# Eight array tiles for the conditioning, a sixth table place and an interleaved last tile in an eight-core AdaLN, attention and FFN kernel

## The chip, the cores and the metric

The kernel runs on the 8 cores of one Trainium2 chip. The batch of 128 sequences is shared out, 16 to a core, and every core reads the whole of the weights. No core talks to another. The metric is the device time in microseconds of the slowest core.

Each core has TensorE (PE, matrix products; its weight loads are shown apart as PEld), VectorE (DVE), ScalarE (ACT), GpSimd (POOL) and SyncE (SP), which here only issues transfers. Each engine works through its own list in order, and the lists are tied together by semaphores.

## The reference

```python
x = x + attn(cond(x, session, lens, channels), w_attn, w_proj, adapter_wte, gating)   # x: 128 x 32 x 512
x = x + ffn(lora(x, weight, adapter_ids), weight, bias, scales)

def cond(x, ...):                      # each sequence: 32 channels by 512 places
    h = gelu(einsum('bct,bch->bht', x * cmask, W_sess[session]) + b_sess[session])    # 32 -> 64
    return (einsum('bht,hs->bst', h, W2) + b2) * tmask                                # 64 -> 32
def attn(a, ...):                      # 32 heads of 16, rotary, causal over 32 tokens,
    ...                                # plus a softmax over 10 adapter tokens, times gating
    return y @ w_proj.T
def lora(x, weight, ids):  return einsum('bsi,boi->bso', x, weight[ids])              # one of 8 tables of 512 x 512
def ffn(x, ...):
    xq = round(x / in_scale) * in_scale
    return round((xq @ (w * w_scale).T + bias) / out_scale)
```

## The kernel before

The 16 sequences of a core are 4 tiles (t = 0 to 3) of 4 sequences, so a tile has 128 rows of 32 tokens each and 512 columns. PSUM has 8 banks of 128 x 512; their names are B_Q, B_K, B_V, B_S (two), B_MIX, B_Y and B_Z.

**Conditioning** of a tile has six steps. `hidden(t)` (L281) multiplies the rows of x by weights that were chosen for their session; `activate(t)` (ACT, L613) is the GELU; `condition(t)` (L298) multiplies by W2; `a_out(t)` (DVE, L784) adds b2 and masks; `turn_a(t)` (L313) transposes; `at_high(t)` (ACT, L617) and `at_low(t)` (DVE, L789) split the result into a high and a low part. A product of full precision is then made of three fp32r products: high by high, high by low, low by high.

The session weights are chosen by products as well. DVE writes a selection matrix (L752), PE multiplies it by the weights of all sessions (L526), and DVE spreads the result into a block-diagonal matrix (L766), so `hidden` is two products of 64 rows, each for two sequences, of 512 columns; `condition` is two products of 128 rows.

**Queries and keys** of a tile (`queries_keys`, L323, 24 products) need the qkv weight. It comes in four chunks by SP's queue (L245), in which the tiles of x (L242) lie between the chunks; `wq_high` (ACT, L601) and `wq_low` (DVE, L776) split each chunk, and the first tile's products follow them chunk by chunk. Behind it, the value third of the weight comes in one transfer (L256).

For tile 0 the rotation follows (`rope`, DVE, L829 to L835), `turn` (L387), the copies and spreading of q and k (L630, L633, L638, L840), `scores` (L399, L406), softmax, `attend` (L436), `turn_values` (L446, L450) and `project` (L465). The keys and values of the adapter tokens are made once: `prefix` (L360, into B_Z), a copy (L794), `turn_prefix` (L375, L377) and the DVE function `prefix` (L801, L805).

**Adapter tables** of 1 MB, one for each sequence, are fetched by POOL (L1022) into 5 places, and the last four into places of their own (`late`). Table n has the place n modulo 5. PE reads the tables of a tile in `adapt(t)` (L489). The order of the lists is written out by hand: in the main loop, from t = 1, a tile's attention is interleaved with the LoRA and feed-forward (`feed_forward`, L513) of the tile before it. After `y2_done` of tile t-1, POOL fetches the next four (then three) tables.

**The last tile** is worked in two halves of its columns, one after the other within each step: project, turn_x, adapt, turn_q, feed_forward, and then four DVE operations on each half (`finish_last`, L936 to L939).

## Time and profile before

| | |
|---|---|
| median of 3 runs | 139.46 us (138.47 to 144.48) |
| the profiled execution | 139.1 us |
| its span, from the first to the last instruction, on core 2 | 136.9 us |
| spans of the other cores | 131.3 to 136.8 us |
| PE busy on core 2 | 123.4 us (90%) |
| DVE, ACT, POOL busy on core 2 | 86.0, 54.9, 46.8 us |
| moved by DMA on core 2 | 25.22 MB, mean 184 GB/s |

The profiled execution took 139.1 us of which the slowest core's span is 136.9. So 2.2 us lie outside the span. PE is busy nine tenths of the span, and a time can be read as PE's work plus the places where PE waits.

### The profile page before, as it was taken

The page shows a single profiled execution, that of the slowest core. Times are in us where ns is not written, and L with a number is a line of the kernel's source. Part 1 is how long each engine was busy: PE and PEld are TensorE (multiplying, and loading weights), DVE is VectorE, ACT ScalarE, POOL GpSimd, SP SyncE. Part 2 cuts the span into 40 slices and gives each one's busy share as a digit, 9 for nine tenths or more (in the row PEclk, how much of TensorE's full clock was granted, in tenths as well). Part 3 has the DMA queues.
Part 4 walks back from the last instruction along what each step waited for, and adds up shares of the span by engine and source line. Part 5 has one row for each costly group of instructions (what it writes and reads, how often), then busy time and mean ns, then how long its engine had stood idle before and what let it go on. Part 6 is the DMA issues. An engine that isn't in the chain of part 4 may idle for free.

```text
span 136.9 us, 2937 instructions; the slowest of 8 cores (131.3 to 136.9 us)
## 1 busy us (share of the span) xinstructions
PE 123.4 (90%) x1227; PEld 85.8 (63%) x1227; DVE 86.0 (63%) x163; ACT 54.9 (40%) x89; POOL 46.8 (34%) x44
## 2 busy tenths in 40 slices
PE   6993899998999969999999999999999888799980
PEld 2630375544885757887398688837887536696570
DVE  2750774889949982887995398735437835243373
ACT  0270480599813667320729114071811662204100
POOL 7493005067697700002427600480881020021000
PEclk9999599999999999999999999999999999999999
DMA  2787980999999940000006999599799997001002
GB/s 38 239 212 228 316 298 12 274 193 338 274 381 362 311 178 5 5 0 0 0 5 194 314 287 335 184 280 268 204 290 273 306 386 213 5 5 51 28 5 77
DMA packets 8093, 25.22 MB, mean 184 GB/s; under 512 B 2440, under 2 KB 2832, under 8 KB 6032
## 3 DMA queue, kind: packets, MB, share of 16 engines
q0 software_dynamic: 2304, 16.78, 39.9%
q1 hardware_dynamic: 4736, 8.19, 19.1%
q10 hardware_dynamic: 1040, 0.06, 0.5%
q8 instruction: 10, 0.16, 0.5%
q14 instruction: 3, 0.02, 0.0%
HBM read 23.98 MB, written 1.05 MB: 183 GB/s over the span
## 4 chain that ended last, share of the span: by engine, by line
PE 69%; DMA 9%; DVE 6%; issue 5%; POOL 5%; ACT 3%; DVEq 0%; ACTq 0%; POOLq 0%
PE ps L323 21%; PE ps L489 11%; DMA s_lora<-in_w_lora,s_lora_rows 9%; PE ps L465 6%; PE ps L513 5%; PE ps L281 3%; PE ps L520 3%; PE ps L446 2%; PE ps L406 2%; PE ps L298 2%; PE ps L436 2%; POOL s_wp_lo L1018 2%; PE ps L425 2%; PE ps L415 2%; PE ps L526 2%
## 5 line engine op out<-in xcount | busy, mean ns | idle before, releaser
L1022 POOL DMA_INDIRECT s_lora<-in_w_lora,s_lora_rows x12 | 12.1, 1008 | 21.4 <-DMA s_lora<-in_w_qkv 10.2
L624 ACT ACTIVATE s_vbd<-ps 32x512 f32<-32x512 f32 x14 | 8.5, 606 | 15.7 <-PE ps L323 15.5
L323 PE MATMUL ps<-s_wqk_hi,s_ath 128*128 128x512 f32 x32 | 13.3, 415 | 0.0
L323 PE MATMUL ps<-s_wqk_lo,s_ath 128*128 128x512 f32 x32 | 12.6, 395 | 0.0
L323 PE MATMUL ps<-s_wqk_hi,s_atl 128*128 128x512 f32 x32 | 12.6, 395 | 0.0
L489 PE MATMUL ps<-s_lora,s_work 128*32 128x512 f32 x96 | 10.9, 595 | 1.3 <-DMA s_lora<-in_w_lora,s_lora_rows 1.3
L1006 POOL TENSOR_TENSOR s_pa<-s_pa,s_sma 128x320 f32<-128x320 f32 x4 | 3.5, 872 | 22.5 <-DVE s_sma L876 22.4
L323 PEld LDWEIGHTS ps<-s_wqk_hi,s_ath 128*128 128x128 f32 x32 | 6.1, 191 | 4.3 <-issue 3.1
L905 DVE TENSOR_TENSOR s_x<-s_x,ps 128x512 f32<-128x512 f32 (+1 forms) x5 | 2.9, 580 | 8.3 <-PE ps L465 8.3
L829 DVE TENSOR_TENSOR s_kbd<-ps,s_cst 128x512 f32<-128x512 f32 x8 | 5.2, 687 | 4.7 <-PE ps L323 4.7
L489 PEld LDWEIGHTS ps<-s_lora,s_work 128*32 128x32 f32 x96 | 3.0, 109 | 7.7 <-issue 7.7
L1022 POOL DMA_INDIRECT s_late<-in_w_lora,s_lora_rows x4 | 3.8, 942 | 10.3 <-PE ps L323 9.4
L323 PEld LDWEIGHTS ps<-s_wqk_hi,s_atl 128*128 128x128 f32 x32 | 6.0, 188 | 1.4
L323 PEld LDWEIGHTS ps<-s_wqk_lo,s_ath 128*128 128x128 f32 x32 | 6.1, 192 | 1.2
L1014 POOL TENSOR_TENSOR s_wv_lo<-s_lora,s_wv_hi 128x512 fp32r<-128x512 f32 x4 | 5.0, 1274 | 4.9 <-ACT s_wv_hi L605 4.9
L323 PE MATMUL ps<-s_wv_hi,s_ath 128*128 128x512 f32 x16 | 6.5, 407 | 0.0
L652 ACT ACTIVATE s_paT<-ps 80x512 f32<-80x512 f32 x4 | 2.4, 594 | 10.3 <-PE ps L425 10.3
L617 ACT ACTIVATE s_ath<-ps 128x512 fp32r<-128x512 f32 x4 | 2.4, 593 | 10.0 <-PE ps L313 10.0
L1010 POOL TENSOR_TENSOR s_o_even<-s_o_even,s_bi 128x512 f32<-128x512 f32 x2 | 2.6, 1288 | 11.1 <-DVE s_o_even L923 11.1
L882 DVE STREAM_TRANSPOSE s_pT<-s_pr 128x512 f32<-128x512 f32 x8 | 5.5, 701 | 1.3 <-ACT s_pr L643 1.3
L323 PE MATMUL ps<-s_wv_lo,s_ath 128*128 128x512 f32 x16 | 6.3, 396 | 0.0
L323 PE MATMUL ps<-s_wv_hi,s_atl 128*128 128x512 f32 x16 | 6.3, 395 | 0.0
(153 smaller groups left out, 300.3 us busy)
## 6 DMA issues: line engine op xcount, KB each, us to landing
s_lora<-in_w_qkv SPq DMA_DIRECT2D x4, 512.0 KB, 9.3
s_x<-in_x SPq DMA_DIRECT2D x4, 256.0 KB, 10.8
s_lora<-in_w_qkv SPq DMA_DIRECT2D x1, 1024.0 KB, 14.7
s_wp_raw<-in_w_proj SPq DMA_DIRECT2D x1, 1024.0 KB, 7.2
s_wf_raw<-in_w_ffn SPq DMA_DIRECT2D x1, 1024.0 KB
out_rows<-s_o_even SPq DMA_DIRECT2D x2, 256.0 KB
s_ws<-in_w_scale SPq DMA_DIRECT2D x1, 256.0 KB, 16.8
s_bi<-in_bias SPq DMA_DIRECT2D x1, 256.0 KB, 24.6
```

What stands on the lines that cost most here:

```text
L281: m = pe.matmul(ps[:, B_H[t][j], :], wbd[r, t, :, :].rearrange("p a h -> p (a h)"), x1[r, t, :], start=True, stop=True)
L323: m = pe.matmul(ps[:, third, :], (ath, atl)[a][:, t, c, :], w, start=(c == 0 and n == 0), stop=(c == KC - 1 and n == 2))
L465: m = pe.matmul(ps[:, PROJ[k], columns(t, k)], (yh, yl)[a][:, c, :], wp[b][:, c, columns(t, k)], start=(n == 0 and c == 0), stop=(n == 2 a ...
L489: m = pe.matmul(ps[rows_of(b), Y2[k], to], work[:, c * P + TOK * b:c * P + TOK * (b + 1)], table(BPT * t + b)[:, c * CH + to.start:c * CH ...
L513: m = pe.matmul(ps[:, Z[k], to], (qh, ql)[a][:, c, :], wf[b][:, c, to], start=(n == 0 and c == 0), stop=(n == 2 and c == KC - 1), skip_gro ...
L520: pe.matmul(ps[:, B_V, :], warm[:, 0:P], warm[:, :], start=True, stop=True)
L624: m = act.activation(vbd[r, :, b, 0:HD], ps[r, B_V, :].rearrange("p (h d) -> p h d", d=HD), ACT.Copy)
L829: dve.tensor_tensor(heads(rot)[:, :, :, lo:lo + half], heads(ps[:, B_Q:B_K + 1, :])[:, :, :, hi:hi + half], table("sin")[:, :, :, lo:lo + ...
L882: dve.transpose(pT[:, k, :, :].rearrange("p h q -> p (h q)"), pr[:, k, :, :].rearrange("p h q -> p (h q)")).then_inc(S["tr_done"], 1)
L1006: pool.tensor_tensor(pa[:, :, :], pa[:, :, :], sma[:, :].unsqueeze(2).broadcast_to([P, HEADS, AD]), ALU.mult).then_inc(S["norma_done"], 1)
L1014: pool.tensor_tensor(wv[1][:, c, :], wq_raw[:, c, 2 * CH:], wv[0][:, c, :].bitcast(F32), ALU.subtract).then_inc(S["v_low"], 1)
L1022: pool.indirect_dma_start(table(n), None, lora_src, bass.IndirectOffsetOnAxis(ap=lora_rows[:, n:n + 1].bitcast(U32), axis=0)).then_inc(arr ...
```

## The change

The conditioning works on one sequence at a time. PE's array can be split in tiles, each with rows and columns of its own, and products on different tiles can run beside one another. `hidden` is now eight products of 32 rows by 64 columns, for four sequences and two halves of the 512 places, and `condition` eight of 64 rows by 32. The block-diagonal matrices go. Their outputs are 256 wide in four banks, so tiles 2 and 3 (`hidden(2)`, `hidden(3)`) can lie side by side in the same banks.

```diff
+                for r in range(BPT):
+                    for h in range(2):
+                        m = pe.matmul(ps[HID * h:HID * (h + 1), B_H[t][r], to], wsel[rows_of(r), t, :], x1[rows_of(r), t, HALF * h:HALF * (h + 1)],
+                                      start=True, stop=True, skip_group_check=True)
...
-                for j in range(2):
-                    m = pe.matmul(ps[HID * j:HID * (j + 1), B_A[t], :], w2bd[:, :], g[t % 2][:, j, :], start=True, stop=True,
-                                  skip_group_check=True)
+                for r in range(BPT):
+                    for h in range(2):
+                        m = pe.matmul(ps[rows_of(r), B_A[t][h], 0:HALF], w2x2[HID * h:HID * (h + 1), :], g[t % 2][HID * h:HID * (h + 1), r, :],
+                                      start=True, stop=True, skip_group_check=True)
...
-                for j in range(2):
-                    act.activation(g[t % 2][:, j, :], ps[:, B_H[t][j], :], ACT.Gelu, bias=hbias[:, j, t:t + 1]).then_inc(S["gelu_done"], 1)
+                for r in range(BPT):
+                    act.activation(g[t % 2][:, r, :], ps[:, B_H[t][r], of], ACT.Gelu,
+                                   bias=hbias[:, BPT * t + r:BPT * t + r + 1]).then_inc(S["gelu_done"], 1)
```

The small loads of ACT's queue become one each for b2 and W2, and b2 goes first. On SP's queue x of tile 3 goes ahead of the value third.

```diff
-            for a in range(2):
-                act.dma_start(w2bd[HID * a:HID * (a + 1), TOK * a:TOK * (a + 1)], w2).then_inc(w2_in, 16)
-            for b in range(BPT):
-                act.dma_start(b2col[rows_of(b), :], b2.rearrange("(p a) -> p a", a=1)).then_inc(b2_in, 16)
+            act.dma_start(b2col[:, :], b2.rearrange("(a p) -> a p", a=1).to_broadcast([BPT, TOK])).then_inc(b2_in, 16)
+            act.dma_start(w2x2[:, :], w2.rearrange("(a h) s -> a h s", a=1).to_broadcast([2, HID, TOK])).then_inc(w2_in, 16)
...
+            load_x(3)
             sp.dma_start(wq_raw[:, :, 2 * CH:], wq_src[:, :, 2 * CH:]).then_inc(wv_in, 16)
-            load_x(3)
```

The weights of tile 0 are selected, chosen and placed alone, and those of the other three tiles after `hidden(0)`. On PE, in the first stretch of the program (names: `s_qT` and `s_kT` hold the selection matrices at first, `s_wsess` the weights of all sessions), the rows of before are:

```order
L520 MATMUL ps<-s_warm 128x512 x9
L526 MATMUL ps<-s_wsess,s_qT 128x64 x4
L533 MATMUL ps<-s_onehot,s_bs 128x16
L526 MATMUL ps<-s_wsess,s_kT 128x64 x4
L281 MATMUL ps<-s_x,s_wbd 128x512 x2
L537 MATMUL ps<-s_warm 128x512 x5
L298 MATMUL ps<-s_g_even,s_w2bd 64x512 x2
```

and those of the change:

```order
L561 MATMUL ps<-s_warm 128x512 x9
L565 MATMUL ps<-s_wsess,s_qT 128x64
L565 MATMUL ps<-s_wsess,s_kT 128x64
L578 MATMUL ps<-s_onehot,s_bs 128x16
L285 MATMUL ps<-s_x,s_wsel 64x256 x8
...
L571 MATMUL ps<-s_warm 128x512 x3
L298 MATMUL ps<-s_g_even,s_w2x 32x256 x8
```

`hidden(0)` moved ahead of six of the eight products that choose weights; those six (left out above) now stand between it and `condition(0)`.

`first_queries_keys` takes for the first tile's 24 products an order that goes by passes over chunks 0 and 1, with the last four behind `wq_low(3)`; on ACT `wq_high(1)` goes ahead of `at_high(0)`. The adapter prefix moves from the shadow of tile 0's rotation, into bank B_K behind the key copy:

```diff
                 if c == 0:
                     pe.wait_ge(ad_in, 16)
-                    done(pe, "a_out", 0)
+                    done(pe, "k_kept", 0)
```

and DVE's `spread_keys(0)` goes ahead of its copy. The first products of tile 1 wait for `adapter_ready`. Between tile 0's keys and tile 1's, PE has in the kernel before (`s_am` is the conditioned tile, `s_kbd` the rotated and later the spread keys, L360 the prefix):

```order
L313 MATMUL ps<-s_cst,s_am_odd 128x128 x4
L281 MATMUL ps<-s_x,s_wbd 128x512 x2
L360 MATMUL ps<-s_lora,s_ad 10x256 x16
L387 MATMUL ps<-s_cst,s_kbd 128x128 x8
L377 MATMUL ps<-s_cst,s_work 128x10 x2
L375 MATMUL ps<-s_work,s_cst 80x256 x2
L377 MATMUL ps<-s_cst,s_work 128x10 x2
L281 MATMUL ps<-s_x,s_wbd 128x512 x2
L399 MATMUL ps<-s_mask_b,s_rep_b 128x512 x2
L406 MATMUL ps<-s_kbd,s_qT 32x128 x32
L298 MATMUL ps<-s_g_even,s_w2bd 64x512 x2
```

and in the changed one:

```order
L310 MATMUL ps<-s_cst,s_am_odd 128x128 x4
L285 MATMUL ps<-s_x,s_wsel 64x256 x16
L402 MATMUL ps<-s_cst,s_kbd 128x128 x8
L298 MATMUL ps<-s_g_even,s_w2x 32x256 x8
L379 MATMUL ps<-s_lora,s_ad 10x256 x16
L393 MATMUL ps<-s_cst,s_work 128x10 x2
L394 MATMUL ps<-s_work,s_cst 80x256
...
L414 MATMUL ps<-s_mask_b,s_rep_b 128x512 x2
L421 MATMUL ps<-s_kbd,s_qT 32x128 x32
L298 MATMUL ps<-s_g_odd,s_w2x 32x256 x8
```

The 16 products of the prefix moved from before the turn of the rotated tile to behind it, `hidden(3)` moved ahead of the turn, and `condition(3)` moved up from behind tile 0's values to ahead of tile 1's products. `turn_a(3)` moves up behind `turn_a(2)`.

DVE takes over one of the four `wp_low` pieces from POOL (`wp_low_first`, ahead of its `keep_v`), and on POOL tile 1's `rope` and `normalise_prefix(0)` move ahead of the other pieces.

A sixth table place, `extra`, lies where the split input of tiles 0 and 1 was. POOL fetches tables 5 to 9 in the first turn of the loop and 10 and 11 in the second (before: 5 to 8, and 9 to 11):

```diff
+HOMES = (0, 1, 2, 3, 4, 0, 1, 2, 3, SLOTS, 4, 0)
...
-                    for n in range(SLOTS + BPT * (t - 1), min(SLOTS + BPT * t, BATCH - LATE)):
+                    for n in ((5, 6, 7, 8, 9), (10, 11))[t - 1]:
+                        if n == 9:
+                            done(pool, "v_done", 1)
                         fetch_lora(n)
```

The last tile's two halves are interleaved:

```diff
+            def last_tile():
+                t = TILES - 1
...
+                adapt_part(t, 0, chunks(t, 1))
+                adapt_part(t, 1, (2,))
+                turn_q_part(t, 0)
+                adapt_part(t, 1, (3,))
+                forward_part(t, 0, 0)
+                turn_q_part(t, 1)
+                forward_part(t, 1, 0)
+                forward_part(t, 0, 1)
+                forward_part(t, 1, 1)
```

where the arguments of `forward_part` are the tile, the half of the output and the half of the input. DVE's list for the last tile stays as it was: both halves of `quantise`, both of `q_low`, then `finish_last`. At the end of PE's list stand, before:

```order
L489 MATMUL ps<-s_late,s_work 32x256 x32
L500 MATMUL ps<-s_cst,s_o_odd 128x128 x4
L513 MATMUL ps<-s_wf_hi,s_qh 128x256 x2
L513 MATMUL ps<-s_wf_lo,s_qh 128x256 x2
L513 MATMUL ps<-s_wf_hi,s_ql 128x256 x2
...
```

and now:

```order
L502 MATMUL ps<-s_late,s_work 32x256 x20
L520 MATMUL ps<-s_cst,s_o_odd 128x128 x2
L502 MATMUL ps<-s_late,s_work 32x256 x4
L528 MATMUL ps<-s_wf_hi,s_qh 128x256 x2
L528 MATMUL ps<-s_wf_lo,s_qh 128x256 x2
L528 MATMUL ps<-s_wf_hi,s_ql 128x256 x2
L520 MATMUL ps<-s_cst,s_o_odd 128x128 x2
...
```

The second half's turn (L520) moved from ahead of the feed-forward into it; of 24 feed-forward products, 18 now come before the first half of the output is complete, and 12 did before.

## Rows read from the trace of the kernel before

**Rows 1.** Spans and mean granted TensorE clock of three cores.
```profile
core 0: 136.8 us, clock 0.999
...
core 2: 136.9 us, clock 0.988
...
core 6: 131.3 us, clock 0.992
```

**Rows 2.** Chain that ended last, core 2: start us, us, what.
```profile
10.73 2.81 issue
13.53 0.76 DVE s_am_even L784
...
15.46 2.01 PE ps L281 x4
```

**Rows 3.** DMA issues on core 2: b2, then weight chunks 2 and 3, each with landings.
```profile
L596 ACTq DMA_DIRECT2D s_b2col<-in_b x4: 437/532/651, 3.0 to 4.8; - x4
...
DMA to landing us min/median/max: 6.0/7.5/8.7
...
L245 SPq DMA_DIRECT2D s_lora<-in_w_qkv x2: 626/634/642, 4.2 to 4.9; - x2
...
DMA to landing us min/median/max: 10.6/11.1/11.6
```

**Rows 4.** Timeline, core 2, ACT and DVE (start us, us, engine, line, operation).
```profile
17.88 1.26 ACT L613 ACTIVATE s_g_odd<-ps,s_hbias 128x512 f32<-128x512 f32 x2
...
19.02 1.06 ACT L601 ACTIVATE s_wqk_hi<-s_lora 128x1024 fp32r<-128x1024 f32 x1
...
20.11 1.23 DVE L776 TENSOR_TENSOR s_wqk_lo<-s_lora,s_wqk_hi 128x1024 fp32r<-128x1024 f32 x1 [0.69 <-ACT s_wqk_hi L601]
```

**Rows 5.** Timeline, core 2, from tile 0's rotation to tile 1's first product.
```profile
24.60 1.29 DVE L829 TENSOR_TENSOR s_kbd<-ps,s_cst 128x512 f32<-128x512 f32 x2 [0.84 <-PE ps L323]
...
25.99 1.92 PE L360 MATMUL ps<-s_lora,s_ad 128*10 128x256 f32 x32
...
28.86 0.41 DVE L794 COPY s_work<-ps 128x256 f32<-128x256 f32 x1
29.10 0.60 ACT L633 ACTIVATE s_kT<-ps 128x512 f32<-128x512 f32 x1
...
31.68 1.16 PE L406 MATMUL ps<-s_kbd,s_qT 64*32 64x128 f32 x64 [0.40 <-DVE s_kbd L840]
...
33.77 0.50 PE L323 MATMUL ps<-s_wqk_hi,s_ath 128*128 128x512 f32 x1
```

**Rows 6.** Timeline, core 2, end of tile 0's attention.
```profile
46.69 0.68 DVE L789 TENSOR_TENSOR s_atl<-ps,s_ath 128x512 fp32r<-128x512 f32 x1
...
47.10 0.63 PE L425 MATMUL ps<-s_cst,s_pa 128*80 128x128 f32 x4 [0.34 <-POOL s_pa L1006]
```

**Rows 7.** Timeline, tile 2's adapt, core 2, then core 0.
```profile
110.17 3.64 PE L489 MATMUL ps<-s_lora,s_work 128*32 128x512 f32 x32 [1.32 <-DMA s_lora<-in_w_lora,s_lora_rows]
...
111.09 3.64 PE L489 MATMUL ps<-s_lora,s_work 128*32 128x512 f32 x32 [2.58 <-DMA s_lora<-in_w_lora,s_lora_rows]
```

**Rows 8.** Page, core 2: GB/s moved, in 40 slices of the span.
```profile
GB/s 38 239 212 228 316 298 12 274 193 338 274 381 362 311 178 5 5 0 0 0 5 194 314 287 335 184 280 268 204 290 273 306 386 213 5 5 51 28 5 77
```

**Rows 9.** Chain that ended last, core 2, the last tile.
```profile
121.49 2.75 PE ps L465 x24
...
128.83 0.50 DVE s_o_odd L912
...
129.81 1.62 PE ps L513 x12
...
131.45 0.44 DVE s_o_odd L936
```

**Rows 10.** Timeline, core 2, conditioning of tile 0 on PE.
```profile
7.05 1.13 PE L281 MATMUL ps<-s_x,s_wbd 64*128 64x512 f32 x4
...
9.63 1.08 PE L298 MATMUL ps<-s_g_even,s_w2bd 128*64 128x512 f32 x4 [0.27 <-ACT s_g_even L613]
```

More of the change, by code:

```diff
@@ L412, in prefix_scores @@
                 if t == 0:
-                    pe.wait_ge(S["adapter_ready"], 1)
+                    done(pe, "a_out", TILES - 1)
                 for c in range(KC):
@@ L472, in turn_x, with adapt_part @@
                     done(pe, "at_low", 3)
-                for k in range(parts(t)):
-                    so_far(pe, "x1_done", t, k)
-                    for c in chunks(t, k):
-                        m = pe.transpose(ps[:, XT[k], chunk(c)], x1[:, t, chunk(c)], ident)
-                    m.then_inc(S["xt_done"], 1)
-            def adapt(t):
+                turn_x_part(t, 0)
+            def adapt_part(t, k, cs):
+                to = columns(t, k)
+                for c in cs:
+                    for b in range(BPT):
+                        m = pe.matmul(ps[rows_of(b), Y2[k], to], work[:, c * P + TOK * b:c * P + TOK * (b + 1)],
+                                      table(BPT * t + b)[:, c * CH + to.start:c * CH + to.stop],
+                                      start=(c == 0), stop=(c == KC - 1), skip_group_check=True)
+                if c == KC - 1:
+                    m.then_inc(S["y2_done"], 1)
@@ L494, in turn_q, with adapt @@
-            def turn_q(t):
-                if t == TILES - 1:
-                    whole(pe, "x1_done", t)
-                for k in range(parts(t)):
-                    so_far(pe, "quant_done", t, k)
-                    for c in chunks(t, k):
-                        m = pe.transpose(ps[:, QT(t)[k], chunk(c)], o[t % 2][:, chunk(c)], ident)
-                    m.then_inc(S["q_turned"], 1)
+            def adapt(t):
+                tables_here(t)
+                done(pe, "xt_kept", t)
+                adapt_part(t, 0, range(KC))
@@ new lines, in turn_q_part, with forward_part @@
+            def turn_q_part(t, k):
+                so_far(pe, "quant_done", t, k)
+                for c in chunks(t, k):
+                    m = pe.transpose(ps[:, QT(t)[k], chunk(c)], o[t % 2][:, chunk(c)], ident)
+                m.then_inc(S["q_turned"], 1)
+            def forward_part(t, k, h):
+                to = columns(t, k)
+                for n, (a, b) in enumerate(passes):
+                    so_far(pe, ("q_high", "q_low")[a], t, h)
+                    for c in chunks(t, h):
+                        m = pe.matmul(ps[:, Z[k], to], (qh, ql)[a][:, c, :], wf[b][:, c, to], start=(n == 0 and c == 0),
+                                      stop=(n == 2 and c == KC - 1), skip_group_check=True)
+                if h == parts(t) - 1:
+                    m.then_inc(S["z_done"], 1)
@@ L955, in _ @@
             a_out(2)
+            a_out(3)
             transpose_weights(0, 0)
```

319 lines of the change are left out of this document (165 added, 154 removed).

## The prediction

> **What bounds the kernel now.** I read the spans of the cores first, because the slowest one counts [rows 1]. Two cores stand at 136.8 and 136.9 us, the fastest at 131.3. The work is the same on each, so some 5 us are waits that not every core has. The clock was 0.988 to 0.999, so it is not the difference as a whole.
>
> Then I read the chain that ended last on core 2, in order of time. It is PE for 69% of the span, and three things stand out. From 10.73 to 13.53 us it waits for nothing that the chain can name, ahead of `a_out(0)` on DVE [rows 2]. That operation also needs b2. The last of the four b2 loads is issued at 4.8 us and the longest takes 8.7 us to land [rows 3], which is 13.5. So b2 is what is late. The products that follow that wait run slowly: `hidden(1)` takes 2.01 us [rows 2] where `hidden(0)` took 1.13 [rows 10]. The second thing is the table wait at 110.17, where PE stood 1.32 us on core 2 and 2.58 on core 0 [rows 7]. The third is the last tile, where PE hands over to DVE and waits several times [rows 9]. Between about 54 and 98 us PE has no wait of weight, and nothing in that stretch is changed but the order of products in a group.
>
> **Start, on core 2.** The conditioning itself gets cheaper. `hidden` and `condition` cost 1.13 and 1.08 us for two products of 512 columns each [rows 10]. The new form moves 256 columns on eight tiles. How well it overlaps no row shows for tiles of 32 rows. The nearest row is `scores`: 32 products of 128 columns, on tiles of 64 by 32, in 1.16 us [rows 5], which is four per tile, so 0.29 us for 128 columns and 0.58 for 256. The other end is no overlap between row strips. Then each of the four strips takes 0.58 or a little less, and a step costs 2.2 us. I take 0.55. It is not worth much by itself, since the stage now ends elsewhere.
>
> With b2 issued first on ACT's queue (at about 1.8 us instead of 3.0 to 4.8, and one load, so by the same 6.0 to 8.7 us it lands at 7.8 to 10.5), `a_out(0)` follows `condition(0)` directly. That one began at 9.63 [rows 10] and stays there, since the same choosing products and filling ones are ahead of it. So `a_out(0)` begins at about 10.2, and the stall of 2.8 us is gone. What is late next is the weight. Chunk 2 is issued at 4.2 and chunk 3 at 4.9 us, and they land 10.6 and 11.6 us later [rows 3], at 14.8 and 16.5. ACT then splits chunk 2 (1.06), runs the GELU of tile 1 and splits chunk 3 (1.06); DVE makes the low part (1.23) [rows 4]. Two GELUs of 512 columns take 1.26 [rows 4]. Four of 256 cost the same if only columns count and 2.5 if only instructions do; I take 1.5, near the first. So ACT is done at 14.8 + 1.06 + 1.5 + 1.06 = 18.4, DVE at 19.7, and the last four products bring the end to 20.7 (before, 24 products and little else filled about 5.6 us, so 0.23 each). Before, the rotation began at 24.60 [rows 5]. The start gives **-3.9 us** on core 2. A slow clock in the first products of this stage would be hidden by the wait for chunk 3.
>
> On core 6 the same kind of sum gives less, some -2, as its stage was not stalled by b2.
>
> **Tile 0 from rotation to tile 1's first product.** Before, this took 33.77 - 24.60 = 9.17 us [rows 5], and the prefix (1.92 us) lay under the rotation. Now the prefix writes B_K and waits for the copy of k, which ended at 29.10 + 0.60 = 29.70, that is 5.1 us after the rotation began. From there everything is in a row: the prefix 1.92, DVE's copy 0.41, the turn of the prefix 0.75 (it ran from 29.3 to 30.0 before), the mask products 0.4, `scores` 1.16 [rows 5], `condition(3)` 0.55, and 0.3 for handovers. That is 10.6 us, so **+1.4 us** is given back. In the rotation's shadow PE now stands idle. DVE's `spread_keys(0)` in front of the copy costs nothing, for it lies under the prefix products; `adapter_ready` comes about 1.5 us behind the turn of the prefix, under mask, scores and `condition(3)`.
>
> **End of tile 0.** `condition(3)` (1.08) and a transpose leave PE's list here, but PE already waited for others: `turn_prefix_weights` began at 47.10, released by POOL [rows 6]. POOL's normalise depends on DVE's sums. DVE now has `wp_low_first` in front, a subtraction like `at_low` at 0.68 [rows 6], and a moved `a_out(3)` does not help since it came after the sums. POOL was 0.35 late by itself, which the new order removes. Net **+0.35 us**. So PE work taken away here turns into waiting.
>
> **Table wait.** Before, five fetches in all had to pass between the first batch and tile 2: tables 12 and 13, then 9, 10 and 11. Table 9 now comes with the first batch. The row of GB/s shows that the first batch drained at slice 25 (184 against 287 to 335 before it) and that there was another hole at slice 28 (204) [rows 8]. So the table moved forward fills holes. At some 290 GB/s 1 MB is 3.6 us, more than the wait of 1.32 or 2.58 [rows 7]. The sum takes the whole wait: **-1.3 us** on core 2 and -2.6 on core 0. The bounds are nothing and these waits. The fetches start earlier with everything else, so the shift of the start is not lost here.
>
> **Last tile.** Before, from the start of `project` at 121.49 to DVE's first operation on the output at 131.45 are 9.96 us [rows 9]. The new order, with the same durations: project 2.75 with 0.23 for two transposes between; the first 8 of adapt's 32 products (3.63 for all) from 3.15 to 4.05; the second transposes to 4.3; 16 products to 6.1, which completes the first half; 4 more, the turn of q at 6.7, 4 more to 7.45. DVE does `quantise` of the first half by 6.65, but its list has the second half's `quantise` next, which needs the second half of adapt (7.45) and takes 0.50 [rows 9]. Only then comes `q_low` of the first half, at 8.0 to 8.5, and the first feed-forward part waits for it until 8.5. Eight and a half plus what is left of that part (0.25), the turn (0.25), and two parts of 6 products (0.7 each) is 10.4. So the first output is **0.45 us later** than before, and DVE's eight operations behind it are as they were. The interleaving saves waits but puts 18 instead of 12 products ahead of the first output.
>
> **Rest.** The loads x of tile 3 and the value third change places; the prefix needs the value third at 26, and it is there at about 21.6. The order of products in `queries_keys` changes no count. DVE's selection work is the same but cut in two.
>
> **Sum, core 2.** -3.9 + 1.4 + 0.35 - 1.3 + 0.45 = -3.0, so a span of 133.9. With the 2.2 us outside the span this is 136.1, against 139.1 of the profiled execution. The median of the runs is 0.36 above the profiled one, and I put 0.2 of it on: **136.3 us**. Core 0 loses more, and core 6 gains under 1 us net, so it stays near 131 and the cores draw together.
>
> The Trainium skill (TensorEngine Tiling (Array Packing), Key Properties) says that a change of tiling mode drains the engine, and the new order has such changes at each conditioning step. The trace agrees in kind: the first product after `condition(2)` takes 0.50 us [rows 5]. With 0.1 us for each of some eight changes the sum would be at most 0.8 us longer, but before had as many.
>
> **Rivals.**
> - *Landings differ.* The stall at the start is a transfer landing late. If b2 still lands late (its 128 pieces of four bytes are the same number), at 12 us instead of 10.5, `a_out(0)` moves by 2 but the weight chain hides most; the gain falls by about 1. If the table wait also stays, 1.3 more is lost: 138.3 to 138.6, within 2%. For it: landing times spread by 2 us between loads of one core. Against: the b2 load is issued 3 us earlier.
> - *The prefix is hidden better than I say.* If weights arrive later than on core 2, and PE's idle time in the rotation takes nothing, or the b2 stall had cost all cores more, the first stage gives 5 instead of 3.9, and the prefix chain 0.9 instead of 1.4: 134.5.
> - *The tiles of 32 rows don't overlap* (the one that ends on the other side). Each `hidden` and `condition` then costs 2.2 us, 1.1 more than before. On the path lie `hidden(0)`, `condition(0)`, `condition(1)`, and behind the rotation `condition(2)` and `condition(3)`. Against my 0.55 that is 1.65 each, five times, so +8.2, of which the weight's landing hides about 2: 142.5. For it: no row shows 32-row tiles. Against: `scores` overlaps both ways of the array. From 1.6 us per step on it makes the kernel slower than 139.46, and from 2.1 slower by 2%.
> - *PE's clock falls in the wait for x of tile 1.* Before, 2.8 us of waiting was followed by products at half speed [rows 2]. Products at half speed for 2 to 3 us would cost 1 to 1.5 us if that fell behind chunk 3's landing: 137.5.
>
> **How the numbers follow.** My forecast with small errors has 0.48, landings and the clock together 0.30, the better case 0.14, non-overlap 0.08. The likeliest is 136.3, and its own range 135.2 to 137.2. The range of all reaches from 134.2 to 138.9. Two per cent, about what a measurement of this kernel can tell, is 2.8 us, so the line is at 136.7. The forecast's case lies on the faster side with 0.40 of its 0.48, and the better case with all of its 0.14. Faster by over 2%: 0.54; within 2%: 0.38; slower: 0.08, all from the tiles that don't overlap.
>
> **What would show it.** On core 2: the rotation of tile 0 begins at 20 to 21.5 us, with no wait for b2 ahead of `a_out(0)`; eight products of `hidden` in 0.5 to 0.7 us; 10 to 11 us from the rotation to tile 1's first product; the first `turn_prefix_weights` still released by POOL; no DMA wait over 0.5 us at tile 2's adapt; and from `project` of the last tile to the first output operation 10.2 to 10.6 us. The forecast fails if `hidden` takes 1 us or more, or if the rotation begins after 22.5.

## The result and the profile after

| | before | after |
|---|---|---|
| median | 140.18 us (4 runs) | 144.13 us (4 runs, 143.62 to 155.46) |
| ratio, 95% interval | 1 | 1.037 (1.021 to 1.054) |
| span of the slowest core, profiled execution | 136.9 us (core 2) | 141.7 us (core 3) |
| spans of the cores | 131.3 to 136.9 us | 136.3 to 141.7 us |

The changed kernel is 3.7% slower, where 136.3 us, faster, was forecast. The ratios here leave out executions in which the cores of one die ran longer at a lower granted clock; the profiled execution of the changed kernel is one of these, but that of the kernel of experiment 2, which has the same loads, is not, and PE waits for W2 there too, 0.9 to 5.3 us on four cores. The spans and mean granted TensorE clock of all cores, after:

```profile
core 0: 136.3 us, clock 0.982
core 1: 139.9 us, clock 0.956
core 2: 136.6 us, clock 0.969
core 3: 141.7 us, clock 0.982
core 4: 140.8 us, clock 0.943
core 5: 136.9 us, clock 0.979
core 6: 141.0 us, clock 0.952
core 7: 139.0 us, clock 0.977
```

Five of the eight cores are above 136.9 us, the slowest of before [rows 1]. The chain that ended last, core 3, from the first loads to the rotation (start us, us, what):

```profile
1.89 0.67 ACTq L635
...
2.60 11.72 DMA s_w2x<-in_w
14.37 1.11 PE ps L298 x16
...
26.44 1.29 DVE s_kbd L882 x2
```

The line at 1.89 is the issue of b2's load, and the line of 11.72 us is the load of W2, 16 KB, issued at 2.60 behind it. Before, `condition(0)` began at 9.63 on core 2 [rows 10]. On core 0 W2 came in time, and the rotation began at 19.4 us. PE, timeline, core 0:

```profile
5.97 0.69 PE L285 MATMUL ps<-s_x,s_wsel 32*64 32x256 f32 x16
...
9.21 0.66 PE L298 MATMUL ps<-s_g_even,s_w2x 64*32 64x256 f32 x16
```

And core 3, the same step, the prefix, and the adapt of tile 2:

```profile
14.37 1.11 PE L298 MATMUL ps<-s_g_even,s_w2x 64*32 64x256 f32 x16 [2.42 <-DMA s_w2x<-in_w]
...
29.65 1.27 PE L402 MATMUL ps<-s_cst,s_kbd 128*128 128x128 f32 x8 [1.75 <-DVE s_kbd L887]
...
31.98 2.97 PE L379 MATMUL ps<-s_lora,s_ad 128*10 128x256 f32 x32
...
37.13 1.16 PE L421 MATMUL ps<-s_kbd,s_qT 64*32 64x128 f32 x64
...
38.65 0.73 PE L316 MATMUL ps<-s_wqk_hi,s_ath_first 128*128 128x512 f32 x2
...
114.18 0.62 PE L502 MATMUL ps<-s_lora,s_work 128*32 128x512 f32 x1
```

PE waited for W2 on six cores, 1.8 to 4.4 us, and `condition(0)` ran 1.11 us there, where it takes 0.66 on core 0. The prefix, 1.92 us before [rows 5], ran 2.97 here, and the adapt of tile 2 has no wait any more [rows 7]. Four stretches over the eight cores:

| | before | after |
|---|---|---|
| `condition(0)` begins | 9.6 to 10.5, two cores 13.4 and 13.7 | 9.2 (core 0), others 11.3 to 14.6 |
| rotation of tile 0 begins | 21.0 to 24.7 | 19.4 (core 0), others 21.4 to 26.4 |
| rotation to tile 1's first product | 9.2 | 10.8 to 12.3 |
| last `project` to first output operation | 10.1 | 11.9 |

W2 is not all that was late. SP issues x of tile 1 between the weight chunks 1 and 2. The issue itself, before on core 2 and after on core 1:

```profile
3.75 0.43 SPq L242 DMA_DIRECT2D s_x<-in_x  x1
...
4.22 1.31 SPq L245 DMA_DIRECT2D s_lora<-in_w_qkv  x2
```

```profile
3.87 4.90 SPq L247 DMA_DIRECT2D s_x<-in_x  x1
8.81 1.81 SPq L250 DMA_DIRECT2D s_lora<-in_w_qkv  x2
```

SP stood in its own queue: on cores 1, 4 and 6 chunk 2 was issued at 8.8 us, where it was issued at 4.2 to 4.5 on every core before.

What follows asks why W2 came late, and what the rest of the change is worth when it does not.

### The profile page after: what moved, and what is told of

Same layout as the page of the kernel before. It is cut to its first block, busy times and chain, and to the rows that moved or that the text cites. A ratio compares the mean times of both kernels' runs of the same rounds, so it can differ in the third digit from the quotient of the medians.

```text
span 141.7 us, 3122 instructions; the slowest of 8 cores (136.3 to 141.7 us)
## 1 busy us (share of the span) xinstructions
PE 126.4 (89%) x1322; PEld 88.3 (62%) x1322; DVE 87.4 (62%) x163; ACT 56.4 (40%) x97; POOL 45.5 (32%) x43
## 4 chain that ended last, share of the span: by engine, by line
PE 63%; DVE 13%; issue 9%; DMA 8%; ACT 2%; ACTq 1%; POOL 1%; POOLq 1%; DVEq 0%
PE ps L316 21%; DMA s_w2x<-in_w 8%; PE ps L502 8%; PE ps L482 6%; PE ps L528 5%; PE ps L421 3%; PE ps L298 2%; PE ps L402 2%; PE ps L379 2%; PE ps L461 2%; DVE s_kbd L882 2%; DVE s_kbd L884 2%; PE ps L430 1%; PE ps L449 1%; PE ps L571 1%
## 5 line engine op out<-in xcount | busy, mean ns | idle before, releaser
L1076 POOL DMA_INDIRECT s_lora<-in_w_lora,s_lora_rows x11 | 11.1, 1011 | 22.5 <-DMA s_lora<-in_w_qkv 11.3
L1068 POOL TENSOR_TENSOR s_wv_lo<-s_lora,s_wv_hi 128x512 fp32r<-128x512 f32 x4 | 5.0, 1277 | 10.6 <-ACT s_wv_hi L645 10.6
L1056 POOL TENSOR_TENSOR s_kbd<-s_kbd 128x512 f32<-128x512 f32 x3 | 4.9, 1618 | 5.5 <-DVE s_kbd L884 5.5
L904 DVE TENSOR_REDUCE s_mx<-ps 128x16 f32<-128x512 f32 x8 | 5.5, 684 | 0.9 <-PE ps L421 0.7
L685 ACT ACTIVATE s_pr<-s_pr 128x512 f32<-128x512 f32 x8 | 5.0, 623 | 2.5 <-DVE s_pr L906 2.5
L402 PE MATMUL ps<-s_cst,s_kbd 128*128 128x128 f32 x32 | 4.4, 276 | 1.8 <-DVE s_kbd L887 1.8
L449 PEld LDWEIGHTS ps<-s_vbd,s_pT 128*32 128x32 f32 x256 | 4.2, 110 | 2.6 <-issue 1.5
L316 PE MATMUL ps<-s_wqk_hi,s_ath_first 128*128 128x512 f32 x16 | 5.8, 457 | 0.0
L906 DVE TENSOR_TENSOR s_pr<-ps,s_mx 128x512 f32<-128x512 f32 x8 | 5.5, 692 | 0.3
L680 ACT ACTIVATE s_kbd<-s_kT,s_cst 128x512 f32<-128x512 f32 x8 | 5.3, 716 | 0.1
L461 PE MATMUL ps<-s_paT,s_avbd 80*128 80x128 f32 x32 | 4.4, 279 | 1.1 <-ACT s_paT L694 1.1
L528 PE MATMUL ps<-s_wf_hi,s_qh 128*128 128x512 f32 (+1 forms) x20 | 5.3, 373 | 0.0
```

What stands on the lines that cost most here:

```text
L316: return pe.matmul(ps[:, third, :], at(a, t)[:, c, :], w, start=(c == 0 and n == 0), stop=(c == KC - 1 and n == 2))
L402: m = pe.transpose(ps[:, bank, chunk(c)], qk[:, a, chunk(c)], ident)
L449: m = pe.matmul(ps[rows_of(j), B_S + k, BPT * VW * i:BPT * VW * (i + 1)], pT[:, k, HPG * j + i, :], vbd[:, HPG * (2 * j + k) + i, :, :].re ...
L461: pe.matmul(ps[:, B_Y, chunk(c)], avbd[:, c, :], paT[:, c, :], start=(c == 0), stop=False, skip_group_check=True)
L528: m = pe.matmul(ps[:, Z[k], to], (qh, ql)[a][:, c, :], wf[b][:, c, to], start=(n == 0 and c == 0), stop=(n == 2 and c == KC - 1), skip_gro ...
L904: dve.tensor_reduce(mx[:, k, :], s[k], AX.X, ALU.max).then_inc(S["max_done"], 1)
```

## The experiments

Each edit is of the changed kernel unless said otherwise. Times of one group were taken beside runs of the kernel before on the same chip: 140.41 us for the first four kernels, 140.72 for the next four, then 139.77, 139.43 and 141.21.

**1. The order of the loads.** W2 first:

```diff
-            act.dma_start(b2col[:, :], ...).then_inc(b2_in, 16)
             act.dma_start(w2x2[:, :], ...).then_inc(w2_in, 16)
+            act.dma_start(b2col[:, :], ...).then_inc(b2_in, 16)
```

> The changed kernel with one edit: the load of W2 is issued ahead of that of b2 (at about 1.8 us instead of 2.5). Theory: W2 lands late because it stands behind b2 and beside the first weight chunk; then W2 lands at 6 to 8 us, the first conditioning products begin at 9 to 10 us on every core, the rotation of tile 0 begins at 19.5 to 21.5, and the time is 138 to 139.5. Rival: the single broadcast load is slow by itself; then those products still begin at 11 to 14.5 us and the time stays near 144.

Measured: 143.7 us, ratio 1.034 (1.026 to 1.042). W2 was in time on every core. Five cores rotated at 19.5 to 22.3 us, with spans from 133.3. On cores 2 and 7 DVE stood 2.6 and 4.9 us for b2 instead; DVE, core 7:

```profile
15.39 0.75 DVE L828 SCALAR_TENSOR_TENSOR s_am_even<-ps,s_b2col,s_work 128x512 f32<-128x512 f32 x1 [4.89 <-issue]
```

On these two cores the stall went over to b2, which is now issued second. But core 0, the slowest (140.7 us), had both in time. There, as on cores 2 and 7, SP took 4.6 to 5.1 us to issue x of tile 1, and the chunks behind it came late. SP and PE, core 0:

```profile
3.93 5.05 SPq L247 DMA_DIRECT2D s_x<-in_x  x1
9.02 1.45 SPq L250 DMA_DIRECT2D s_lora<-in_w_qkv  x2
...
16.54 1.11 PE L285 MATMUL ps<-s_x,s_wsel 32*64 32x256 f32 x16 [2.03 <-DMA s_x<-in_x]
```

These three cores rotated at 25.4 to 26.5. So W2's lateness and SP's standing are two things, and the second stays when W2 is in time. Next, all six loads as before the change (two of W2, four of b2):

> The changed kernel with the small loads of the kernel before: two of W2 (64 rows each), then four of b2. Theory (the order decides): W2 is in time, but b2 is late again, as before: the DVE step of tile 0 waits until 12 to 13.5 us and the time is 1 to 2 us above that with W2 first. Rival (a broadcast load is slow by itself): this one is the fastest of the variants of loads, 138 to 139.

Measured: 140.76 us, 1.004 (0.999 to 1.010). W2 was in time everywhere, DVE stood 2.1 to 3.5 us for b2 on three cores, and SP issued chunk 2 at 4.2 to 4.3 us on every core. Against 144.13 us the loads alone account for some 3.4 us, nearly all of the loss. Then the other way round, the kernel before with b2 as one load first and W2's two loads behind it:

> The kernel before, with one edit: b2 comes in one broadcast load, issued ahead of the two loads of W2. If b2 was what the first DVE step waited for, and if W2 isn't pushed late by it, the start is 1.5 to 2.5 us earlier on the slow cores and the time is 137.5 to 138.5. If a W2 load issued at 2.5 us or later lands at 11 to 14 us here too, the first conditioning product waits for it and the time is 141 to 143.

Measured: 141.2 us, 1.013 (1.001 to 1.024). The old kernel gets the new wait, 2.1 to 6.4 us on four cores. PE, core 1:

```profile
16.04 1.98 PE L298 MATMUL ps<-s_g_even,s_w2bd 128*64 128x512 f32 x4 [6.39 <-DMA s_w2bd<-in_w]
```

So W2 is late in either kernel when b2's one load is ahead of it. SP's standing came with it as well: chunk 2 was issued at 7.2 to 8.7 us on five cores.

**2. The last tile** in its old order, alone:

> The changed kernel with the last tile's steps in the order of before, one after the other. From the last tile's projection to the first output operation of DVE: 9.9 to 10.1 us instead of 11.9, so the time is 1.5 to 2 us below the changed kernel's. Rival: the interleaving costs nothing by itself and the 1.9 us come from the slow clock; then the time is the same within 0.5 us.

Measured: 142.72 us; from the last `project` to the first output operation 10.19 us instead of 11.86. The interleaving costs 1.67 us on every core. The time is 1.4 us under the changed kernel's.

**3. b2 by POOL's queue**, as POOL's first operation, and W2 at 1.8 us:

```diff
+            pool.dma_start(b2col[:, :], ...).then_inc(b2_in, 16)
             pool.iota(places[:, :], ...)
```

> The changed kernel, with b2 loaded by POOL's queue as POOL's first operation (about 0.5 us, ahead of its iota), and W2 by ACT's queue at 1.8 us, where b2's load was. Theory, the small loads are late because they are issued beside or behind the weight chunks (2.6 us and later): with both issued before 2 us no core waits over 0.5 us for W2 or for b2, tile 0's rotation begins at 19.4 to 20.8 us on cores with a full clock and near 22.3 where the clock has fallen at the start, no core begins it after 23, and the time is 137 to 138 us, 2 to 3% under the changed kernel. Rival, landing times scatter whatever the order: some core still stands 2 to 5 us in a_out(0) or condition(0), and the time is that of the run with W2 first, 143 to 144. A third outcome: POOL's own transfer of 4-byte pieces takes 8 us or more, and a_out(0) starts at 11 instead of 10.7.

Measured: 141.9 us, 1.018 (1.002 to 1.035). POOL issued b2's load at 1.3 us. b2 was never late and W2 on one core only, but neither theory had what came in their place: x of tile 0 was late on two cores (3.1 and 3.7 us; in the next three kernels, which have the same loads, on one or two cores each by 2.9 to 4.1), SP took 5.3 to 5.8 us to issue the first two weight chunks on three cores (1.1 before), and DVE's first operations waited for POOL. DVE and POOL, core 2 of this run:

```profile
2.75 2.00 DVE L781 TENSOR_SCALAR s_cmask<-s_ints,s_cst 128x16 f32<-128x16 int32 x1 [1.62 <-DMA s_cst<-in_cst_d]
...
2.78 1.94 POOL L1081 MEMSET s_vbd<- 128x2176 f32 x1
```

The zeroing of `vbd` ended at 3.25 us in the changed kernel, and now lies on DVE's small selection operations, of which the first takes 2.00 us instead of 0.35. The selection matrix follows at 5.04 instead of 3.70, so 1.3 us are lost. The three runs on this base share its start, so their stretches say more than their times.

*Prefix back in the rotation's shadow* (in a free half of B_V, its copy on DVE ahead of `at_low(1)`):

```diff
             hidden(3)
+            for c in range(KC):
+                prefix(c)
             turn(0)
             condition(2)
-            for c in range(KC):
-                prefix(c)
```

> The run with b2 on POOL's queue, and besides the adapter prefix goes back into the shadow of tile 0's rotation: its products into a free half of bank B_V ahead of the turn, its copy on DVE ahead of at_low(1). Theory, the prefix behind the key copy costs what it takes (1.92 of products and 0.4 of copy) less what was hidden: from the rotation to tile 1's first product 9.2 to 9.6 us instead of 10.8, on cores where the prefix ran at half clock 3 us less; the time is 1.4 to 2 us under the run with b2 on POOL's queue. Rival, the copy of the keys and their spreading set the pace: 10.2 us or more, and the time within 0.5 us of that run.

Measured: 142.33 us, 1.025 (1.014 to 1.036), no gain in the time. From the rotation to tile 1's first product 9.1 us on three cores, 10.0 to 11.4 on five. On core 2, one of the five, `scores` took 1.96 us instead of 1.16. Half expected, half the rival.

*DVE's list for the last tile half by half* (`quantise` and `q_low` of the first half, then of the second):

> The run with b2 on POOL's queue, and besides DVE's list for the last tile goes half by half: quantise and q_low of the first half, then of the second. Theory, the interleaved PE order is held up by DVE's list, in which q_low of the first half stands behind quantise of the second: from project(3) to the first output operation 10.6 to 11.0 us instead of 11.86, so 0.9 to 1.2 us saved, still more than the 10.2 of the old order, for 18 instead of 12 products stand ahead of the first output. Rival, the second half of adapt between them is what is late, whatever DVE's order: 11.6 or more, no change in the time.

Measured: 142.48 us, 1.023 (1.000 to 1.047); the stretch takes 11.57 us instead of 11.86. The theory fell: DVE's list holds up 0.3 us of the 1.7.

*Five table places again:*

> The run with b2 on POOL's queue, and besides the sixth table place is taken out again: tables 5 to 8 are fetched in the first turn, 9 to 11 in the second, as before the change. Theory, the sixth place had removed a wait for tables at tile 2's adapt: it comes back with 1.3 to 2.6 us on most cores, and the time is 1 to 2 us longer than with six places. Rival, the wait was one of transfers that drained late on two cores only, and the sixth place changes nothing on the slowest core: no wait over 0.5 us on the slowest core, and the times equal within 0.5 us.

Measured: 143.77 us, 1.031 (1.012 to 1.050). The wait for tables is back on four cores, with 1.3 to 2.4 us. PE, core 2:

```profile
113.92 3.64 PE L502 MATMUL ps<-s_lora,s_work 128*32 128x512 f32 x32 [2.41 <-DMA s_lora<-in_w_lora,s_lora_rows]
```

The time is 1.9 us above the run with six places, so the sixth place works as forecast.

**4. b2's pieces, or W2's form?** b2's load is 128 pieces of 4 bytes. Here it is loaded at the same place of the queue as one row in one partition, and PE makes the column:

```diff
-            act.dma_start(b2col[:, :], b2.rearrange("(a p) -> a p", a=1).to_broadcast([BPT, TOK])).then_inc(b2_in, 16)
+            act.dma_start(b2row[:, :, :], b2.rearrange("(a b p) -> a b p", a=1, b=1).to_broadcast([1, BPT, TOK])).then_inc(b2_in, 16)
...
+            pe.matmul(ps[:, B_BIAS, BATCH:BATCH + 1], b2row..., const("blk4", 1)[:, 0:1], ...)
```

> The changed kernel, with b2 loaded at the same place of ACT's queue as one row in one partition (4 pieces of 128 bytes instead of 128 pieces of 4), and turned into a column on PE by a product with 1, plus one small copy on DVE. Nothing else of the queues is moved: W2 is still issued behind it, at about 2.5 us. Theory A, it is b2's 128 pieces of four bytes that hold up what is issued behind them: W2 now lands by 9 us on every core, the rest of the constants (222 KB on SP's queue, issued at 2.1) in 4.5 to 6 us instead of up to 10.5, no wait over 0.5 us at condition(0) or a_out(0), rotation at 19.4 to 20.8 us (22.3 where the clock fell), slowest core 136 to 137.5, time 138 to 139.5. Theory B, it is W2's later issue beside the weight chunks that makes it late, whatever b2's form: condition(0) still waits 2 to 4 us for W2 on some cores and the time stays at 143 to 144.

Measured: 144.9 us, 1.038 (1.026 to 1.050). Theory A fell as far as W2 goes: five cores wait 0.8 to 4.5 us for it. But it held for the constants of SP's queue: they land 4.3 to 5.7 us after issue on every core, where the changed kernel has up to 10.5. SP's standing was gone too, with chunk 2 issued by 4.7 us on every core. The row has a price of its own, since its product stands ahead of `hidden(0)`: PE waited 0.7 to 2.1 us for it on five cores. The same row in the kernel before:

> The kernel before, with b2 as one row in one partition, issued first (where the earlier run of the kernel before with b2 first had its 128 pieces of four bytes), then W2's two loads at 2.4 and 3.0 us. Theory A (the pieces are the cause): neither W2 nor b2 is late, where that run had DMA waits of 2.1 to 6.4 us at condition(0) on four cores; the kernel before loses its own stall of up to 2.8 us in a_out(0), and the time is 137 to 139, 1 to 2% under the kernel before. Theory B (issue time): W2 is late as in that run, with the time at 141.

Measured: 140.38 us, 1.005 (0.999 to 1.011). W2's two loads were in time within 0.8 us, where PE had waited 2.1 to 6.4 with b2's pieces ahead, so in this kernel the pieces were what made W2 late. But now PE waited 0.8 to 1.1 us for the row on three cores, and the old table wait stayed (up to 2.8 us), so there was no gain. Two more kernels carry the row and W2's one load:

> The changed kernel with b2 as one row, and the last tile in the order of before. Expected under both theories 1.7 us below the run with b2 as a row alone, as the last tile's own part is: project(3) to the first output operation 10.2 us instead of 11.86. If the landing of b2 was the cause of the rest: 136 to 138 us, 1.5 to 3% under the kernel before.

> The same with the adapter prefix besides back in the shadow of tile 0's rotation. Where PE keeps its clock, rotation to tile 1's first product takes 9.2 instead of 10.8 us, as on three cores of the earlier run of this form; where the clock falls behind the wait for the turned keys, scores at half speed give most of it back (that run had 9.1 to 11.4 us over its cores). Time 0.5 to 1.6 us under the run without it, if the scatter allows; rival, within 0.5 us of it.

Measured: 143.12 us (1.028, 1.017 to 1.039) and 141.8 us (1.016, 1.004 to 1.027). The last tile gives 1.8 and the prefix in the shadow 1.3 us, while the wait for W2 stays, 2.2 to 4.4 us on cores 1, 3, 5 and 7 in both. Of the loads, what differs between this group and the old kernel with the row is W2's form. So that was changed alone, on top of b2's row:

```diff
-            act.dma_start(w2x2[:, :], w2.rearrange("(a h) s -> a h s", a=1).to_broadcast([2, HID, TOK])).then_inc(w2_in, 16)
+            for a in range(2):
+                act.dma_start(w2x2[HID * a:HID * (a + 1), :], w2).then_inc(w2_in, 16)
```

> The changed kernel with b2 as one row (as in the earlier run), and W2 as two loads over 64 partitions each, at about 2.4 and 3.0 us, instead of one over 128 at 2.5. Theory F (form): the two land by 10.5 us, as in the run of the kernel before with the row ahead, and no core waits over 1 us for W2 at condition(0); slowest core 138, time 139 to 141, 3% under the run with the one load (144.9). Theory T (issued beside the first weight chunk): W2 is as late as with one load, 2 to 4.5 us of waiting at condition(0) on several cores, and the time 144 to 145.

Measured: 140.22 us, 1.010 (1.005 to 1.014), 4.7 us under the run with one load. No core waits for W2, which lands within 5.8 to 7.7 us of its issue (median of the two loads, by core). The waits for the row stay, up to 1.5 us. PE, core 3, first with one load, then with two:

```profile
16.58 1.11 PE L298 MATMUL ps<-s_g_even,s_w2x 64*32 64x256 f32 x16 [4.53 <-DMA s_w2x<-in_w]
```

```profile
13.58 1.11 PE L298 MATMUL ps<-s_g_even,s_w2x 64*32 64x256 f32 x16
```

The missing fourth case, b2 in its pieces first and W2 as two loads:

> The changed kernel, with W2 as two loads over 64 partitions (2.5 and 3.1 us) behind b2's load, which stays one load in 128 pieces of four bytes; nothing else. If the form of W2 is the whole cause, the waits at condition(0) vanish as they did with b2 as a row, and the time is 140 to 140.5. If b2's pieces ahead of it also hold it up, as in the kernel before with b2 first (waits of 2.1 to 6.4 us on four cores), several cores wait 2 to 5 us for W2, the constants of SP's queue land in 7 to 11 us, and the time is 142 to 144.

Measured: 145.42 us (five runs, 141.79 to 145.79, too scattered for a ratio). What decides is the waits: PE stands 0.5 to 5.1 us for W2 on seven cores, the constants land in 4.5 to 11.7, and SP issues chunk 2 as late as 9.1 us. DMA issues, core 4:

```profile
s_cst<-in_cst_d SPq DMA_DIRECT2D x1, 222.0 KB, 11.7
s_w2x<-in_w ACTq DMA_DIRECT2D x2, 8.0 KB, 9.1
```

| medians, us | W2 one load | W2 two loads |
|---|---|---|
| b2 in 128 pieces ahead | 144.1 (the change) | 145.4 (one run at 141.8) |
| b2 as a row ahead | 144.9 | 140.2 |

Either of the two is enough to make W2 late when it is issued second, at about 2.5 us. Neither is enough by itself: issued first, at 1.8, the same one load was in time on every core. The company of the weights matters too. Here SP issues them only when W2 is there (`sp.wait_ge(w2_in, 16)` ahead of `load_wq(0)`):

> The changed kernel as it is (b2's load, then W2's one load), but SP issues the first weight chunk only when W2 has landed. Theory T (weights beside it): with no weight chunk in flight W2 lands 2.5 to 3.5 us after its issue, at 5 to 6 us, on every core; no wait at condition(0); the weights then come 3 us later, the rotation begins at 22 to 23 on all cores alike and the spans draw together at 136 to 137.5, time 139 to 139.5. Theory F (form, or the pieces of b2 ahead of it): W2 lands at 9 us and later on some cores all the same; then the weights start later still and the time is 146 or more.

Measured: 142.58 us, 1.023 (1.011 to 1.035). No core waits at `condition(0)`; SP went on at 6.8 to 8.8 us, so W2, issued at 2.5, took 4.3 to 6.2 us without them, and SP then issued x of tile 1 in 0.4 us on every core. The time that was won is lost again on x of tile 1, for which PE waits 0.9 to 5.4 us on seven cores, and on the weights: two cores rotate at 26.5 and 26.6. So a large part of W2's delay is there only beside the weights.

**5. What is left of the change.** W2 as two loads at 1.8 and 2.4 us, b2's row at 3.0 with its product just ahead of `condition(0)`; then the same with the old last tile and the prefix in the shadow; then these two with the loads of before:

> The changed kernel with ACT's queue as: two W2 loads at 1.8 and 2.4 us (as before the change), then b2 as one row at 3.0, turned into a column on PE just ahead of condition(0). Both theories expect W2 in time. b2's row may be late: in the earlier run the row issued at 1.8 landed at 6.5 to 8.0 us, so 5 to 6 us after issue, which gives 8 to 9.2 here, ahead of its use at 9.6. Then no wait over 0.5 us at the start, rotation at 19.4 to 20.5 (22.3 where the clock fell), slowest core 136, time 138 to 138.5. If one small load beside the weights can take 9 us and more whatever it is, some cores wait 2 to 3 us for the row and the time is 140 to 141, as with the loads of before.

> The same loads (two of W2, b2's row), the last tile in the order of before, and the adapter prefix in the shadow of tile 0's rotation; what is left of the change is the conditioning in eight array tiles, the choice of weights in two steps, the order by passes and the sixth table place. From the run with these loads alone: -1.7 for the last tile, -1.6 for the prefix on cores that keep their clock. Slowest core 132.5 to 134, time 135 to 136.5, 3 to 4% under the kernel before. If the start's stall is only moved to another load: 138 to 139.

> The changed kernel with the loads of before (two of W2, then four of b2), the last tile in the order of before and the prefix in the rotation's shadow. Left of the change are the conditioning in eight array tiles, the choice of weights in two steps, the order by passes, DVE's wp_low_first and the sixth table place. From the changed kernel with the loads of before (140.8 us): -1.7 for the last tile and -1.0 to -1.6 for the prefix, so 137.6 to 138.2, 1 to 2% under the kernel before; what remains of a stall is b2's, up to 3.5 us on one or two cores. If the two do not add up there: 139 to 140.

Measured: 140.46 us (139.39 to 156.69), 137.92 us (0.993, 0.987 to 0.999) and 138.34 us (0.992, 0.987 to 0.997). In the first PE waited up to 1.4 us for the row. The last two are faster than the changed kernel and lie 0.7% and 0.8% under the kernel before, less than half of the 2% that this document counts as a difference, and less than I had expected of them (3 to 4%, and 1 to 2%). Spans of the third, and the end of its prefix and scores on core 5:

```profile
core 0: 136.2 us, clock 0.975
...
core 5: 131.2 us, clock 0.987
```

```profile
22.11 1.92 PE L380 MATMUL ps<-s_lora,s_ad 128*10 128x256 f32 x32
...
28.33 1.16 PE L423 MATMUL ps<-s_kbd,s_qT 64*32 64x128 f32 x64
...
29.85 0.74 PE L317 MATMUL ps<-s_wqk_hi,s_ath_first 128*128 128x512 f32 x2
```

The rotation began at 20.73 there, so the stretch is 9.1 us again, as on cores 4, 6 and 7. On cores 0 to 3 it is 10.3 to 11.2, with `scores` at 1.54 to 1.96 us. Core 0 is the slowest of this run with no load late: `hidden(0)` takes 1.16 us there, `condition(0)` 1.11 and the stretch 10.4. What is left is b2, for which DVE stands 2.4 and 3.5 us on cores 1 and 6, and half speed: `condition(0)` takes 1.11 us on seven of the eight cores, and rotations begin at 20.7 to 24.1.

## Why the prediction was wrong

**The step that failed** is "That one began at 9.63 [rows 10] and stays there, since the same choosing products and filling ones are ahead of it". I counted what stands ahead of `condition(0)` on PE, and not that it waits for W2, whose load had become one and had moved from 1.8 us to 2.5, behind b2. The expected end of the stall at b2 (2.8 us on core 2) came, but with a wait for W2 in its place, and the rotation began at 21.4 to 26.4 us on seven cores instead of 20.7. I had costed the loads as a gain, by their issue times and the landings of [rows 3]; those rows are of loads in another form, and I took them for this one. A second step of the same sum failed with it: "Chunk 2 is issued at 4.2 and chunk 3 at 4.9 us". That held for the loads of before; on three cores of the changed kernel SP stood in its queue and issued chunk 2 at 8.8 us.

The Trainium skill (DMA: Bandwidth & Descriptors, Rules for kernel authors) has the rule that spoke against this edit: a leading broadcast dimension of c copies confines a load to at most c of the 16 DMA engines. By it W2's one load ran on 2 engines and b2's on 4, where before each load of 64 or 32 partitions could use 16. The four cases above fit that reading: by the rule W2 stood behind 32 tiny pieces on each of 4 engines, or had 64 pieces of its own on each of 2, and either made it late. No view here shows the engines apart, so the runs show that form and order are the cause, and the rule is an explanation of why, which is not shown. SP's standing goes with b2's form: chunk 2 was issued as late as 8.7 to 9.1 us in each of the five kernels in which b2's pieces came as one load on ACT's queue with the weights beside them, and by 4.7 us on every core of the ten in which b2 came as four loads or as a row. Why a load of 0.5 KB on ACT's queue stops SP is open.

**Point by point.**
- `hidden` 0.69 us and `condition` 0.66 at full speed against my 0.55, and four GELUs 1.57 against 1.5: right (`hidden(0)` took 1.16 on core 3, at half speed). Tiles of 32 rows do overlap; that rival is out.
- Rotation at 20.7: 19.4 on core 0 and 19.5 to 20.1 on three cores of the run with W2 first. Where no load was late and PE kept its speed, it came 0.6 to 1.3 us earlier than I had said.
- Rotation to tile 1's first product 10.6: 10.8 on four cores, 12.0 to 12.3 on the others. Two things make the excess. On core 3 the prefix took 2.97 us behind the idle time in the rotation's shadow, with a granted clock of 0.66 from 32.0 to 35.2 us, between the levels of 2.4 and 1.2 GHz. On core 0, at full speed, `condition(2)` stood 0.89 us for ACT's GELUs, which I had not counted in the shadow.
- From tile 1's first product to tile 0's `project` 17.65 us, before 17.08: +0.57, predicted +0.35.
- Table wait gone on all cores: right, and its return with five places confirms it.
- Last tile +0.45: measured +1.7 on every core. The old order alone gives 1.67 back. The term was mis-sized: DVE's first `quantise` began 7.2 us after `project` where I had 6.15, and what follows took 0.4 us more. Against the order of before (6.23 and 10.12) `quantise` comes 0.93 us later and the output operation another 0.81 behind it. That is about what the added products take: 24 instead of 16 of adapt's 32 now stand ahead of `quantise` (64 rows of the trace in 3.66 us, so 0.9 us for eight products), and six more of the feed-forward ahead of the output (0.12 us each, 0.7 in all). So the interleaving saved next to none of the waits that I had set against them.
- The rival "Landings differ" had the right kind of cause and the wrong load: it let b2 be late by 1.5 us and ended at 138.6. The load that stopped PE was W2, which no rival names.

So of the loss the loads are the largest part, 3.4 us. With the loads of before the change comes out even (1.004), which is still 4.5 us above the forecast of 136.3: DVE's stall for b2 is back, the last tile costs 1.3 more than its term and the prefix up to 1.8 more. With the last tile and the prefix undone too it is 0.8% faster than before. That is what the sound parts were worth together, and less than I had given them. How it divides is not shown; half speed at the start and behind the rotation, as on core 0 of the last run, is in it, and so is that only some cores had core 2's stall to lose.

## What to carry to other kernels

Treat the form of a small load as part of its cost: merging W2's two loads over 64 partitions into one broadcast load, issued second beside the weights, cost 4.7 us here, while the issue that was saved is half a microsecond; 4-byte pieces in one load ahead of the two held PE up by as much as 5.1 us, and another engine's queue by as much. When an edit reorders a queue, list for each load behind the moved one who waits for it first, and size the gain on every core, not on the slowest alone. Before interleaving, count the work that then stands ahead of the first result and price it at the rate of the trace: fourteen products more cost 1.7 us here.

## What the runs showed of the hardware that I had not expected

- A 16 KB load took 11.7 us to land (issued 2.60, PE released at 14.37; in another run PE stood for it until 17.07), and 4.3 to 6.2 us with no weight chunk beside it.
- An issue on SP's queue can itself stand: x of tile 1 took up to 5.3 us to issue with b2's pieces in one load on ACT's queue, 0.4 to 0.8 with b2 as four loads or as a row.
- b2's 128 pieces of 4 bytes slow what is on the other queue too: the 222 KB of constants took up to 11.7 us with them ahead in one load, and 4.3 to 5.7 with b2 as a row.
- A small DVE operation of 0.35 us takes 2.00 when POOL zeroes SBUF beside it. The Trainium skill (SBUF — State Buffer, Who interferes with whom) says that in its two-port modes DVE needs a port pair that it shares with GpSimd, and that whoever has it holds it for the whole instruction. DVE's end at 4.75 us and POOL's at 4.72 agree with that; in which mode this operation ran no view here shows.
- Half speed does not always show in the granted clock: `condition(0)` takes 1.11 us on core 4, where the clock from 12 to 16 us is 0.50, and on core 3, where it is 1.00:

```profile
12.00:16.00 4.00, 3.16 (x23) 1.55 (x24) 1.79 (x4) 1.07 (x2) 0.00 (x0) 0.50 1.01 346
```

```profile
12.00:16.00 4.00, 1.64 (x18) 0.51 (x19) 0.42 (x1) 0.64 (x1) 0.00 (x0) 1.00 1.01 310
```

  (stretch, its length, busy time of PE, its weight loads, DVE, ACT and POOL, granted clock, DMA share, GB/s; core 4, then core 3). The wait for W2 is not what slows it: with b2's row and W2's two loads no core waits for W2, and `condition(0)` takes 1.11 us on all eight. On core 3 PE stood still ahead of it, from 11.95 to 14.37 us. What decides between the two kinds stays open.
- In the three kernels with b2's row and W2's one load, every wait for W2 of over 1 us is on a core with an odd number. Why is not known.
